# Weights of the score maxima: one 128-column tile per row half in place of two 64-column tiles

## The chip, the cores and the metric

The kernel runs on one core of a Trainium2 chip. The metric is the device time of one execution in microseconds (us); three runs of the kernel before gave 3075.95, 3078.49 and 3078.8, median 3078.49. Engines are named as in the profile: PE is TensorE's matmul, PEld its weight load, DVE VectorE, ACT ScalarE, POOL GpSimd.

## The reference

Four layers follow one another on an input of shape (2, 256, 64, 64). The change lies in the first, an attention with four heads over 4096 positions for each of two images, so eight heads in all:

```python
qkv = jnp.einsum('oc,bct->bot', w_qkv, xn) + b_qkv[None, :, None]
q, k, v = jnp.split(qkv.reshape(b * NH, 3 * ch, t), 3, axis=1)        # ch = 64, t = 4096
w = jnp.einsum('bct,bcs->bts', q * scale, k * scale)
w = jax.nn.softmax(w.astype(jnp.float32), axis=-1).astype(qkv.dtype)
a = jnp.einsum('bts,bcs->bct', w, v).reshape(b, c, t)
```

A depthwise-convolution attention, a gating layer and a group normalisation over selected channels come after it; they are not touched.

## The kernel before

The attention layer runs 64 steps, eight blocks of 512 queries in each of eight heads. A step g walks over 32 chunks c of 128 keys. For each chunk TensorE makes the scores (`scores`, L1580, into `st`): four matmuls, two passes over a split into high and low bfloat16 parts, each pass as two tiles of 64 keys that lie side by side in the array's columns and contract over 128 rows. ScalarE takes the exponential (L682, into `prob`), and TensorE multiplies it into the values (`weighted_values`, L1590, into `pvo`), for the chunk two places earlier. GpSimd and VectorE add up the exponentials (L600, L960, L964).

The softmax needs the row maximum of step g + 1 before that step begins. So TensorE makes the scores of the next step once more, roughly, from the high parts alone (`unit`, L1559, into `mx[0]` and `mx[1]`), and VectorE takes the maximum over each result (`unit_max`, L940). A unit is 128 queries (s) by 1024 keys, and a step has 16 units. They are worked off in eight visits of two units each, at the chunks that the table `VISITS` names (c = 2, 6, 10, 13, 14, 19, 22, 25). The order on TensorE is thus written out by hand: scores, then a visit if the chunk has one, then the weighted values of two chunks before. In 63 steps there is a following step to prepare, which makes 504 visits; the 16 units of the first step are made ahead of the loop, in `prepare_first`.

In a unit the contraction has only 64 rows (DH = 64), so rows 0 to 63 of the array serve one block of 512 keys (`k_h1`, r = 0) and rows 64 to 127 the other (`k_hl`, r = 1); `q_hh` holds the queries twice, once on each half of the partitions. The stationary operand is the queries, the moving operand the keys. Before a unit TensorE waits for `mx_free`, with which VectorE hands back one of the two buffers; after it, `mx_ready` tells VectorE.

Of the kernel before, what the change touches and what calls it, by code (L numbers as in the profile page):

```python
# [18 lines left out]
P = 128  # L19
# [3 lines left out]
TB = 512  # L23
# [3 lines left out]
NH, DH = 4, 64  # L27
# [95 lines left out]
def build(nc, x, w_qkv_t, w_proj_t, vectors, w1_t, w_out_t, mlp_t, k_norm, rel_table, w2_qk, w2_v_t, w2_exp_t, out):  # L123
    ctx = ExitStack()
    with ctx:
# [47 lines left out]
        q_hh = early([P, RING * TB], BF16)  # L173
# [4 lines left out]
        k_hl, k_h1 = [[k_even[n], k_odd[n]] for n in range(2)]  # L178
# [99 lines left out]
        mx = [ctx.enter_context(nc.psum_tensor(f"mx{i}", [P, 2, TB], F32)) for i in range(2)]  # L278
# [133 lines left out]
        def q_block(g, first=0, n=TB):  # L412
            at = g % RING * TB + first
            return slice(at, at + n)
# [1024 lines left out]
        def _(pe):  # L1439
            def attention_layer():  # L1440
# [56 lines left out]
                def prepare_first():  # L1497

                    qk_biases(0)
                    pe.wait_ge(head_w_ready, 1)  # L1500
                    for i in range(NTB + LAG + 1):
                        if i < NTB:
                            if i >= 2:
                                pe.wait_ge(lo_done, (i - 1) * 2)
                            for k in range(KT):
                                last = pe.matmul(bank[i % 2], w_head[:, k, 0:2 * DH],
                                                 X[:, 0, k, i * TB:(i + 1) * TB], start=(k == 0), stop=(k == KT - 1))
                            last.then_inc(qk_ready, 1)
                        if i == 0:
                            pe.wait_ge(bqk_ready, 1)  # L1510
                            v_biases(0)
                        if i == 1:
                            out_bias(0)
                        if V_LAG <= i < NTB + V_LAG:
                            if i > V_LAG:
                                pe.wait_ge(v_copied, i - V_LAG)
                            else:
                                pe.wait_ge(o_copied, 1)
                                pe.wait_ge(pair_w_ready, 1)
                            make_values(0, i - V_LAG, pvo)  # L1520
                        for u in first_units(i):
                            if u % VISIT_UNITS == 0:
                                parts_done(min(i - 1, NTB))
                            unit(0, u)
                    pe.wait_ge(v_copied, NTB)
                    turn_max(0)
# [25 lines left out]
                def unit(g, u):  # L1552

                    hh, s, key_blocks = g // NTB, u % SUBS, u // SUBS
                    pe.wait_ge(mx_free, g * UNITS + (u + 1))
                    for half in range(2):
                        for r, k_hi in enumerate((k_h1, k_hl)):
                            rows, first = slice(r * DH, (r + 1) * DH), (2 * key_blocks + r) * TB
                            last = pe.matmul(mx[u % 2][half * DH:(half + 1) * DH, r, :],  # L1559
                                             q_hh[rows, q_block(g, s * P + half * DH, DH)],  # L1560
                                             k_hi[hh % 2][rows, first:first + TB], start=True, stop=True,
                                             tile_position=(r * DH, half * DH))
                    last.then_inc(mx_ready, 1)

                def turn_max(g):
# [47 lines left out]
                def step(hh, tb):  # L1613
# [4 lines left out]
                    def visit(c):  # L1618
                        for u in visit_of(hh, tb, c):
                            if c == min(VISITS) and v_first:  # L1620
                                pe.wait_ge(v_copied, (hh // V_HEADS + 1) * NTB)
                            if tb == NTB - 1 and u == 0:
                                parts_done((hh + 1) * NTB + NTB - 1)
                            if tb == NTB - 1 and u == UNITS - SUBS:
                                parts_done((hh + 1) * NTB + NTB)
                            unit(g + 1, u)
# [338 lines left out]
```

## Time and profile before

| what | value |
|---|---|
| time of the three runs, median | 3078.49 us |
| time of the profiled execution | 3076.08 us |
| span of the profiled execution, first to last instruction | 3074.3 us |
| PE busy | 2927.0 us, 95% |
| DVE busy | 2171.7 us, 71% |
| POOL busy | 1790.4 us, 58% |
| ACT busy | 1599.8 us, 52% |
| mean granted TensorE clock | 0.987 |

The profile is of one execution. Its busy time of PE counts every matmul from its start to a modelled end; matmuls follow each other more closely than they last, so the steps between starts tell more than the durations. Durations of matmuls of one kind can be compared among themselves: where a matmul is recorded as longer than its like, it stood waiting for its weights.

### The profile page before, as it was taken

The numbers are of one execution on the slowest core, as the hardware profiler recorded it, in microseconds if no ns is written. First come the engines' busy times: TensorE is split into PE (matmuls) and PEld (weight loads), VectorE is DVE, ScalarE is ACT, GpSimd is POOL, SyncE is SP. The second block draws the span as 40 slices with busy tenths as digits, with TensorE's granted clock in tenths as the row PEclk, the third lists the DMA queues.
The fourth block names the chain that finished last, engine by engine and source line by source line (L and its number), as shares of the span: only waits on it lengthen the run. The fifth ranks groups of instructions, "written<-read, shape, count | busy, mean of one in ns | idle before, by whom it ended". The sixth has DMA issues, their size and how long they took to land.

```text
span 3074.3 us, 65921 instructions
## 1 busy us (share of the span) xinstructions
PE 2927.0 (95%) x27966; PEld 1599.3 (52%) x27966; DVE 2171.7 (71%) x2692; ACT 1599.8 (52%) x2743; POOL 1790.4 (58%) x845
## 2 busy tenths in 40 slices
PE   5999999999999999999999999999999989999994
PEld 3455555565555555555555555555555553555454
DVE  5788888868777787578788886778777564424554
ACT  3566666656566666366566665666555513131241
POOL 3777777757677777377777776777777720000000
PEclk9999999999999999999999999999999999999997
DMA  3000000000000000000000000000000011000002
GB/s 124 1 1 1 1 1 1 1 1 1 1 1 1 1 1 1 1 1 1 1 1 1 1 1 1 1 1 1 17 12 3 1 20 25 3 2 12 0 1 109
DMA packets 6643, 28.04 MB, mean 9 GB/s; under 512 B 864, under 2 KB 2272, under 8 KB 4320
## 3 DMA queue, kind: packets, MB, share of 16 engines
q1 hardware_dynamic: 6368, 24.00, 2.5%
q8 instruction: 219, 3.59, 0.5%
q14 instruction: 56, 0.46, 0.1%
HBM read 15.61 MB, written 8.39 MB: 8 GB/s over the span
## 4 chain that ended last, share of the span: by engine, by line
PE 87%; ACT 6%; issue 3%; DVE 3%; POOL 1%; DMA 0%; SPq 0%; ACTq 0%; POOLq 0%; DVEq 0%
PE pvo L1590 27%; PE st L1580 26%; PE mx L1559 9%; PE misc L1547 3%; PE mx L1693 3%; ACT arena L631 3%; ACT arena L682 2%; PE mx L1857 1%; PE st L1693 1%; PE mx L1818 1%; PE st L1712 1%; PE mx L1712 1%; PE st L1609 1%; PE st L1780 1%; PE mx L1609 1%
## 5 line engine op out<-in xcount | busy, mean ns | idle before, releaser
L682 ACT ACTIVATE arena<-st 128x512 f32<-128x512 f32 x2048 | 1213.3, 596 | 889.3 <-PE st L1580 870.9
L600 POOL TENSOR_TENSOR arena<-arena 128x1024 f32<-128x1024 f32 x640 | 1512.0, 2363 | 88.5 <-ACT arena L682 41.7
L940 DVE TENSOR_REDUCE arena<-mx 128x1 f32<-128x1024 f32 x1024 | 1200.3, 1215 | 309.2 <-PE mx L1559 300.2
L1580 PE MATMUL st<-arena 128*64 128x512 bf16 x8192 | 1276.2, 380 | 15.1 <-ACT arena L682 14.4
L1590 PE MATMUL pvo<-arena 128*64 128x256 f32 x8192 | 1285.9, 385 | 1.5 <-ACT arena L682 1.4
L1590 PEld LDWEIGHTS pvo<-arena 128*64 128x64 f32 x8192 | 598.3, 136 | 416.8 <-issue 156.1
L1580 PEld LDWEIGHTS st<-arena 128*64 128x64 bf16 x8192 | 504.2, 110 | 379.8 <-ACT arena L682 70.5
L596 POOL TENSOR_TENSOR arena<-arena 128x1024 f32<-128x1024 f32 x64 | 151.1, 2361 | 597.2 <-ACT arena L682 597.2
L1559 PE MATMUL mx<-arena 64*64 64x512 bf16 x4096 | 323.6, 390 | 12.0 <-DVE arena L940 12.0
L618 POOL IOTA arena<- 128x256 f32 x1 | 0.3, 345 | 364.1 <-DVE X L1258 364.1
L1559 PEld LDWEIGHTS mx<-arena 64*64 64x64 bf16 x4096 | 74.8, 105 | 223.4 <-issue 135.6
L964 DVE TENSOR_TENSOR arena<-arena 128x1024 f32<-128x1024 f32 x128 | 159.6, 1247 | 31.3 <-ACT arena L682 22.2
L978 DVE RECIPROCAL misc<-misc 128x128 f32<-128x128 f32 x128 | 113.7, 934 | 75.4 <-PE misc L1600 75.4
L1693 PE MATMUL mx<-arena 32*32 32x512 f32 x2304 | 151.0, 608 | 14.3 <-DVE arena L1115 9.5
L919 DVE SCALAR_TENSOR_TENSOR arena<-misc,arena 64x512 bf16<-64x512 f32 x112 | 83.9, 749 | 79.4 <-ACT arena L631 77.6
L960 DVE TENSOR_TENSOR arena<-arena 128x1024 f32<-128x1024 f32 x64 | 105.5, 1649 | 19.7 <-ACT arena L682 19.4
L1693 PEld LDWEIGHTS mx<-arena 32*32 32x32 f32 x2304 | 87.9, 104 | 49.8 <-issue 17.5
L1547 PE MATMUL misc<-X,arena 128*64 128x512 f32 x448 | 108.5, 605 | 0.0
L603 POOL TENSOR_TENSOR arena<-arena 128x512 f32<-128x512 f32 x64 | 82.5, 1288 | 5.0
L637 ACT ACTIVATE arena<-arena 64x512 bf16<-64x512 bf16 x128 | 80.4, 628 | 3.2
L1693 PE MATMUL pvo<-arena 32*32 32x512 f32 x576 | 79.4, 622 | 0.0
L1693 PE MATMUL misc<-arena 32*32 32x512 f32 x576 | 79.3, 622 | 0.0
(268 smaller groups left out, 1992.6 us busy)
## 6 DMA issues: line engine op xcount, KB each, us to landing
X<-in_x SPq DMA_DIRECT2D x8, 1024.0 KB, 12.6
out<-X SPq DMA_DIRECT2D x8, 1024.0 KB, 9.2
arena<-in_rel_table SPq DMA_DIRECT2D x8, 364.5 KB, 5.5
arena<-in_w_qkv_t SPq DMA_DIRECT2D x1, 768.0 KB, 11.8
arena<-in_w_t SPq DMA_DIRECT2D x2, 288.0 KB, 3.3
arena<-in_w_t SPq DMA_DIRECT2D x1, 384.0 KB, 3.4
arena<-in_w_t SPq DMA_DIRECT2D x2, 192.0 KB, 3.1
arena<-in_w_proj_t SPq DMA_DIRECT2D x1, 256.0 KB, 12.0
```

The source lines that it names most:

```text
L596: pool.tensor_tensor(acc_pool[:, :, :], prob[:, 0, :, :], prob[:, 1, :, :], ALU.add).then_inc(pool_sums, 2)
L600: pool.tensor_tensor(acc_pool[:, :, :], acc_pool[:, :, :], prob[:, j % NBUF, :, :], ALU.add).then_inc(pool_sums, 1)
L682: act.activation(prob[:, j % NBUF, c % 2, :], st[:, c % 2, :], ACT.Exp, scale=SCALE0).then_inc(exp_done, 1)
L940: dve.tensor_reduce(part_max[:, u % SUBS, u // SUBS:u // SUBS + 1], mx[u % 2][:, :, :].rearrange("p r n -> p (r n)"), AX.X, ALU.max).then_ ...
L960: dve.tensor_tensor(acc_dve[:, :, :], prob[:, (j - 1) % NBUF, :, :], prob[:, j % NBUF, :, :], ALU.add).then_inc(dve_sums, 2)
L964: dve.tensor_tensor(acc_dve[:, :, :], acc_dve[:, :, :], prob[:, j % NBUF, :, :], ALU.add).then_inc(dve_sums, 1)
L978: dve.reciprocal(inv[:, cols], misc[:, cols]).then_inc(inv_ready, 1)
L1547: last = pe.matmul(misc[cols, :], w_head[:, k, cols], X[:, hh // NH, k, tb * TB:(tb + 1) * TB], start=(k == 0), stop=(k == KT - 1))
L1559: last = pe.matmul(mx[u % 2][half * DH:(half + 1) * DH, r, :], q_hh[rows, q_block(g, s * P + half * DH, DH)], k_hi[hh % 2][rows, first:fir ...
L1580: last = pe.matmul(st[half * DH:(half + 1) * DH, c % 2, :], k_side[par][:, first_key:first_key + DH], q_side[:, q_block(g)], start=(k_side ...
L1590: last = pe.matmul(pvo[half * DH:(half + 1) * DH, 0:QB], v_sb[:, c, h * DH:(h + 1) * DH], prob[:, j % NBUF, c % 2, half * QB:(half + 1) * QB],
L1693: last = pe.matmul(part[to:to + QR, :], diag[n % 2][src, k, t, :], H[src, k, i * ROWS + dy:(i + 1) * ROWS + dy, dx:dx + IMG], start=(t == ...
```

## The change

The two tiles of 64 query columns in a unit become one tile of 128. Before, a unit loads four weights of 64 rows by 64 columns, one for each quarter of the array, and runs four matmuls of 512 columns over them; each block of keys streams past twice, once for each half of the queries. After, it loads two weights of 64 rows by 128 columns and runs two matmuls. The result in `mx` is the same, element by element, and so are the buffers, the waits, the places of the visits and all other engines' programs.

```diff
                     hh, s, key_blocks = g // NTB, u % SUBS, u // SUBS
                     pe.wait_ge(mx_free, g * UNITS + (u + 1))
-                    for half in range(2):
-                        for r, k_hi in enumerate((k_h1, k_hl)):
-                            rows, first = slice(r * DH, (r + 1) * DH), (2 * key_blocks + r) * TB
-                            last = pe.matmul(mx[u % 2][half * DH:(half + 1) * DH, r, :],
-                                             q_hh[rows, q_block(g, s * P + half * DH, DH)],
-                                             k_hi[hh % 2][rows, first:first + TB], start=True, stop=True,
-                                             tile_position=(r * DH, half * DH))
+                    for r, k_hi in enumerate((k_h1, k_hl)):
+                        rows, first = slice(r * DH, (r + 1) * DH), (2 * key_blocks + r) * TB
+                        last = pe.matmul(mx[u % 2][:, r, :], q_hh[rows, q_block(g, s * P, P)],
+                                         k_hi[hh % 2][rows, first:first + TB], start=True, stop=True,
+                                         tile_position=(r * DH, 0))
                     last.then_inc(mx_ready, 1)
```

On TensorE, in the loop over the steps, the visit at c = 2 and its surroundings stand like this before (`st` scores, `mx` maxima, `pvo` weighted values; the shape is that of the result):

```order
L1590 MATMUL pvo<-arena 64x256 x2
L1580 MATMUL st<-arena 64x512 x4
L1590 MATMUL pvo<-arena 64x256 x2
L1580 MATMUL st<-arena 64x512 x4
L1559 MATMUL mx<-arena 64x512 x8
L1590 MATMUL pvo<-arena 64x256 x2
L1580 MATMUL st<-arena 64x512 x4
```

and like this after, where the lines have moved up by one or two:

```order
L1588 MATMUL pvo<-arena 64x256 x2
L1578 MATMUL st<-arena 64x512 x4
L1588 MATMUL pvo<-arena 64x256 x2
L1578 MATMUL st<-arena 64x512 x4
L1558 MATMUL mx<-arena 128x512 x4
L1588 MATMUL pvo<-arena 64x256 x2
L1578 MATMUL st<-arena 64x512 x4
```

Eight matmuls of a visit have become four of twice the width; nothing has changed place.

## Rows read from the trace of the kernel before

**Rows 1.** The page: busy time by engine, chain that ended last by engine, then line.

```profile
PE 2927.0 (95%) x27966; PEld 1599.3 (52%) x27966; DVE 2171.7 (71%) x2692; ACT 1599.8 (52%) x2743; POOL 1790.4 (58%) x845
...
PE 87%; ACT 6%; issue 3%; DVE 3%; POOL 1%; DMA 0%; SPq 0%; ACTq 0%; POOLq 0%; DVEq 0%
PE pvo L1590 27%; PE st L1580 26%; PE mx L1559 9%; PE misc L1547 3%; PE mx L1693 3%; ACT arena L631 3%; ACT arena L682 2%; PE mx L1857 1%; PE st L1693 1%; PE mx L1818 1%; PE st L1712 1%; PE mx L1712 1%; PE st L1609 1%; PE st L1780 1%; PE mx L1609 1%
```

**Rows 2.** The page's groups: busy us, mean ns of one, idle us before, releaser.

```profile
L940 DVE TENSOR_REDUCE arena<-mx 128x1 f32<-128x1024 f32 x1024 | 1200.3, 1215 | 309.2 <-PE mx L1559 300.2
...
L1559 PE MATMUL mx<-arena 64*64 64x512 bf16 x4096 | 323.6, 390 | 12.0 <-DVE arena L940 12.0
```

**Rows 3.** The chain that ended last around one visit: start us, us, what.

```profile
1000.20 0.43 PE st L1580 x4
1000.64 0.56 PE mx L1559 x8
1001.19 0.58 PE pvo L1590 x4
1001.77 0.43 PE st L1580 x4
1002.21 0.43 PE pvo L1590 x4
```

**Rows 4.** Timeline of the same visit, PE, pair by pair: start us, us, what.

```profile
1000.25 0.39 PE L1580 MATMUL st<-arena 128*64 128x512 bf16 x2
1000.57 0.41 PE L1559 MATMUL mx<-arena 64*64 64x512 bf16 x4
...
1000.81 0.39 PE L1559 MATMUL mx<-arena 64*64 64x512 bf16 x4
1001.12 0.44 PE L1590 MATMUL pvo<-arena 128*64 128x256 f32 x2
...
1001.39 0.39 PE L1590 MATMUL pvo<-arena 128*64 128x256 f32 x2
1001.60 0.39 PE L1580 MATMUL st<-arena 128*64 128x512 bf16 x2
```

**Rows 5.** This visit: L1559, then L1590's first and second pair; ns min/median/max.

```profile
L1559 PEld LDWEIGHTS mx<-arena x8: 103/104/106, 1000.6 to 1000.6; 64*64 64x64 bf16 x8
L1559 PE MATMUL mx<-arena x8: 376/388/400, 1000.6 to 1000.8; 64*64 64x512 bf16 x8
...
L1590 PE MATMUL pvo<-arena x2: 430/430/430, 1001.1 to 1001.1; 128*64 128x256 f32 x2
...
L1590 PE MATMUL pvo<-arena x2: 379/379/379, 1001.4 to 1001.4; 128*64 128x256 f32 x2
```

**Rows 6.** Line L1763 of the second layer, 64 rows by 128 columns: ns min/median/max.

```profile
L1763 PEld LDWEIGHTS st<-arena x64: 182/184/187, 2591.5 to 2791.4; 64*128 64x128 f32 x64
L1763 PE MATMUL st<-arena x64: 589/641/694, 2591.5 to 2791.8; 64*128 64x512 f32 x64
```

**Rows 7.** Timeline of L1763 and its neighbour L1768, PE: start us, us, what.

```profile
2591.55 0.70 PE L1763 MATMUL st<-arena 64*128 64x512 f32 x2 [1.68 <-DVE arena L1221]
...
2592.08 0.59 PE L1763 MATMUL st<-arena 64*128 64x512 f32 x2
2592.60 0.70 PE L1768 MATMUL mx<-arena 128*128 128x512 f32 x1
```

**Rows 8.** Weight loads by shape, 1000 to 2000 us: busy us, mean ns, idle before.

```profile
L1590 PEld LDWEIGHTS pvo<-arena 128*64 128x64 f32 x3344 | 244.0, 136 | 170.1 <-issue 65.4 <-ACT arena L669 9.9 <-ACT arena L682 0.6
L1580 PEld LDWEIGHTS st<-arena 128*64 128x64 bf16 x3346 | 205.7, 110 | 155.4 <-ACT arena L682 28.8 <-issue 15.6
L1559 PEld LDWEIGHTS mx<-arena 64*64 64x64 bf16 x1672 | 30.2, 104 | 85.3 <-issue 54.1 <-DVE arena L940 31.3
...
L1568 PEld LDWEIGHTS misc<-arena 128*33 128x33 bf16 x104 | 8.0, 98 | 4.9
...
L1609 PEld LDWEIGHTS st<-arena 128*128 128x128 f32 x32 | 5.9, 190 | 7.5 <-issue 7.5
```

**Rows 9.** PE's waits, longest in total: us in total, times, longest us.

```profile
PE st L1580 <- ACT arena L682: 14.4, 63, 1.3
PE mx L1559 <- DVE arena L940: 12.0, 18, 1.2
```

## The prediction

> **What bounds the kernel now.** I read the page's busy times first, then the chain that ended last. TensorE is busy for 95% of the span and has 87% of the chain [rows 1]; the loop's own lines lead it, weighted values 27%, scores 26%, and the maxima, the line that changes, 9%. VectorE is at 71% and waits 300.2 us for the maxima, while TensorE waits for VectorE's maxima only 12.0 us in 18 places, and 14.4 us for ScalarE's exponentials [rows 2, 9]. So what a visit costs on TensorE is paid in full, nearly everywhere.
>
> Then I looked at what one visit costs. In the chain four matmuls of scores, or of weighted values, take 0.43 us, so 0.215 us for a pair that runs side by side. The eight of a visit take 0.56 and the four weighted values behind them 0.58, together 1.14 where two times 0.43 would be 0.86 [rows 3]: a visit costs 0.28 us beyond its streaming. The timeline shows where, as steps from start to start [rows 4]. The last pair of scores to the first four of the maxima: 0.32, which is 0.10 over a pair's step. First four to second four: 0.24, or 0.02 over. Second four to weighted values: 0.31, 0.10 over. The first pair of these to its second pair: 0.27, 0.05 over. The step after that is 0.21 again. The two 0.10 stand where the shape of the tiles changes (128 x 64 to 64 x 64 and back). The 0.02 and 0.05 stand in the first matmuls after each change, which are recorded longer than their like: 400 ns against 376 for the maxima, 430 against 379 for the weighted values [rows 5]. These wait for weights that could not be brought in during the matmul ahead. I call that the uncovered load; it is 24 ns and 51 ns.
>
> **The change, part by part.** It takes away half of line L1559's matmuls, 2048 of 4096, and half of its loads. That invites taking half of 323.6 us [rows 2] off, and this is the first thing to refuse: the four matmuls of a unit already run side by side, within 0.01 us of each other (0.41 us for four that last 0.40), and the step from four to four is that of a pair, 0.215, plus the 0.02 of weights [rows 4, 5]. A unit of two matmuls of 512 columns takes the same step, provided they also run side by side. The trace has this shape, 64 rows by 128 columns, in the second layer: two start together and both end within 0.70 us, and the next two follow at 0.53 [rows 7], although in f32. So streaming: 0. Issue: the four starts lie some 3 ns apart, so fewer instructions free nothing that is waited for: 0. The second unit's loads run while the first unit streams, as now; they have 0.2 us for it, and the longest load of any shape here takes 190 ns [rows 8]: 0.
>
> What is left is three terms per visit, times 504 visits of the loop (4096 matmuls are 512 visits; eight of those lie ahead of the loop, under other waits).
>
> Entry and exit. The shape still changes twice in each visit, now to 64 x 128 and back. From 64 x 128 to 128 x 128 the step is 0.52 us for an f32 matmul [rows 7] that would otherwise step at about 0.53 less its uncovered load of 0.105 (694 less 589 [rows 6]), hence 0.42 to 0.43: about 0.10 over, as now. What differs is that the change waits for the last matmul started, the fourth of four, some 10 ns behind the first; of two it is the second, some 7 ns behind if they start as pairs do here. I take 3 ns off, with 0 and 7 as ends: 504 x 3 ns = 1.5 us less, ends 0 and 3.5.
>
> The uncovered load at entry is the open term. No row here shows a bf16 load of 128 columns. The ends: nothing uncovered, as in all loads that run behind a matmul, so 24 ns less; or 105 ns, as the f32 load of just this shape has [rows 6], so 81 ns more. In time, 12.1 us less to 40.8 us more. Between them stand two readings. If volume counts, nothing changes: four loads of 64 x 64 bring the same 128 columns of queries for two row halves as two loads of 64 x 128, and the four were all in after 24 ns. If the columns of one load count, it doubles: in f32 the uncovered part is 51 ns for 64 columns [rows 5] and 105 for 128 [rows 6], so bf16 would go from 24 to about 49, 25 more. The loads' own records are f32 136 and 190 ns for 64 and 128 columns, 54 more; bf16 98 ns for 33 columns and 104 to 110 for 64, only 6 to 12 more for 31 columns [rows 8], so bf16 grows far less with width than f32. I take 24 ns, unchanged, since that is the row nearest in type, line and operand, and keep both ends.
>
> Beside this sum: the Trainium skill, "TensorE: Matmul & The Clock Gate", section "Weight-path perf modes — Fast Weight Load (FWL) and DoubleRow", has weights of 128 columns that are not FP32 read in four parts at once, about twice as fast where measured; and "TensorEngine Tiling (Array Packing)", section "Restrictions", says that column tiling switches this off, which the old form has and the new one has not. By it twice the columns at twice the speed would leave 24 ns, an estimate, and the sum would be the same; at the full four times it would be about 12 ns, which is the faster rival below. No row here can show it.
>
> The exit's uncovered load (51 ns) belongs to the weighted values, whose weights stay as they are: 0. VectorE gets a unit when its last matmul ends; that moves with the terms above, by at most tens of ns against a maximum of 1215 ns [rows 2]. Where TensorE waits for VectorE, in 18 places, a shorter visit gains nothing, which is too few to count. The other engines' programs and all transfers stay.
>
> **The sum.** 504 x (0 - 3 ns) = 1.5 us less. Against the profiled execution, 3076.1 - 1.5 = 3074.6 us. The median of the runs is 2.4 us above that execution, so I give 3077.0. A measurement of this kernel can tell about 0.2%, 6.2 us, from no change; that is 12 ns per visit.
>
> **Rivals.**
> First, slower: the uncovered load goes by the columns of a load and doubles. Per visit 25 - 3 = 22 ns, in all 11 us more: 3089.6. It is slower by over 0.2% from an uncovered load of some 39 ns on. For it: f32, where the uncovered part doubles exactly. Against it: the small growth of bf16 records with width. With f32's full 105 ns it would be 78 ns a visit, 39 us, 3118; against that stands that bf16's 64 columns already cost half of f32's. In a sentence by itself: the Trainium skill's section "LDWEIGHTS (loading the stationary operand)" on the same TensorE page has a load's time as its columns over 1.2 GHz, which for 64 more columns makes 53 ns, as an estimate 27 us in all; the f32 records agree (54 ns more), the bf16 ones do not (6 to 12 ns more for 31 columns).
>
> Second, faster: the wide bf16 load is quicker than four narrow ones, and half or all of the 24 ns goes. Per visit 12 + 3 = 15 ns, 7.6 us less, 3070.9; with all of it 27 ns, 13.6 us less, 3064.9. For it: one load per row half has less to fetch in turn than two. Against it: the four narrow loads start within 10 ns and last no longer than a lone one would, 103 to 106 ns [rows 5], so there is no sign that they hold each other up.
>
> Third, the change does not do what it says: the two row halves run one after the other in bf16. Then each of 1008 units takes a pair's step more, 0.215 us, 217 us in all: 3295. The f32 rows speak against it [rows 7].
>
> **How the numbers follow.** Forecast, uncovered load between 15 and 38 ns: 0.56. Slower by columns: 0.25. Faster: 0.17. One after the other: 0.02. So faster by over 0.2% has 0.17, within 0.2% 0.56, slower by over 0.2% 0.27. The range takes in the forecast, the half-hidden load of the faster rival (3070.9) and the doubled load (3089.6), each with some 1.5 to 2 us for the runs' own spread: 3069 to 3091. Outside lie a load hidden wholly, one near f32's price, and halves in turn, less than 0.2 together.
>
> **What would show it.** In the profile after, L1558 should have 2048 matmuls and 2048 loads. Side by side: two of a visit's matmuls start together, the next two about 0.24 us later. Entry and exit: 0.32 and 0.31 us from start to start as now, 0.10 over a pair's step. Uncovered load: the first pair's duration less the second's; 24 ns bears the forecast out, near 50 the slower rival, 12 or less the faster one. In the chain a visit with the weighted values behind it should again take 1.14 us. The forecast is wrong if any of these steps differs by over 12 ns, or if a new wait of TensorE for VectorE appears at L1558.

## The result, and the profile after

The changed kernel took 3069.67 us (median of 10 runs, 3067.98 to 3071.71), the kernel before 3077.84 us (10 runs, 3075.95 to 3078.96): a ratio of 0.9975, 95% interval 0.9966 to 0.9985, so 8.2 us or a quarter of a per cent faster. The profiled execution has a span of 3067.3 us against 3074.3.

The visit that answers to [rows 3] looks like this in the chain that ended last of the changed kernel (start us, us, what):

```profile
993.98 0.43 PE st L1578 x4
994.41 0.54 PE mx L1558 x4
994.95 0.58 PE pvo L1588 x4
995.53 0.43 PE st L1578 x4
```

Half the matmuls, and 0.54 us in place of 0.56: the visit with the weighted values behind it takes 1.12 us, before 1.14. The same visit in the timeline, PE, pair by pair, answers to [rows 4]:

```profile
994.02 0.38 PE L1578 MATMUL st<-arena 128*64 128x512 bf16 x2
994.34 0.39 PE L1558 MATMUL mx<-arena 64*128 64x512 bf16 x2
...
994.57 0.38 PE L1558 MATMUL mx<-arena 64*128 64x512 bf16 x2
994.88 0.44 PE L1588 MATMUL pvo<-arena 128*64 128x256 f32 x2
```

From scores to maxima 0.32 us as before, from first to second pair 0.23 where it was 0.24, from there to the weighted values 0.31. The two matmuls of a unit start within 4 ns of each other, so the row halves do run side by side. The difference sits in the loads and the first pair, as the durations of this visit and of the whole line show, which answer to [rows 5] and [rows 2]:

```profile
L1558 PEld LDWEIGHTS mx<-arena x4: 92/94/96, 994.3 to 994.4; 64*128 64x128 bf16 x4
L1558 PE MATMUL mx<-arena x4: 376/382/387, 994.3 to 994.6; 64*128 64x512 bf16 x4
```

```profile
L1558 PE MATMUL mx<-arena 64*128 64x512 bf16 x2048 | 313.0, 383 | 12.2 <-DVE arena L940 12.2
...
L1558 PEld LDWEIGHTS mx<-arena 64*128 64x128 bf16 x2048 | 59.2, 94 | 223.5 <-issue 171.5
```

The uncovered load, first pair less second, is 387 - 376 = 11 ns, where the four narrow tiles had 24. A load of 128 columns is recorded with 92 to 96 ns, shorter than one of 64 columns (103 to 106). The first weighted values behind the visit are as they were, 430 ns.

In nanoseconds, as medians of all visits of the trace from start to start: last scores to first maxima 309 before, 312 after; first to second unit 240 and 226.5; last maxima to weighted values 306 and 306, where the last maxima start 10 ns behind the first of their unit before and 3 ns after. That is 3 - 13.5 - 7 = -17.5, so 17.5 ns less per visit. A step of the loop went from 36.02 to 35.88 us, 0.14 us or eight times 17.5 ns. The last scores of the loop start at 2453.1 us in place of 2461.6 (same lines, first and last start):

```profile
L1578 PE MATMUL st<-arena x8192: 379/379/636, 83.0 to 2453.1; 128*64 128x512 bf16 x200
```

So the loop gave 8.5 us. The rest of the span, with the same code in both, took 612.7 us before and 614.2 after. In the two profiled executions its start had a mean granted clock of 0.98 before and 0.96 after, so mostly the upper of the two levels, 2.4 GHz (busy us by engine, PE first, then the clock, DMA share and GB/s):

```profile
2500.00:2660.00 160.00, 147.97 (x2526) 83.84 (x2527) 63.12 (x155) 45.66 (x82) 1.07 (x1) 0.98 0.12 17
```

```profile
2492.00:2652.00 160.00, 149.58 (x2523) 85.33 (x2524) 61.70 (x152) 44.21 (x80) 0.64 (x1) 0.96 0.12 17
```

These 1.5 us stand beside the change; the medians of ten runs, which differ by 8.2 us, hardly show them.

### The profile page after: what moved, and what is told of

Read it like the earlier page. It is cut to its first block, busy times and chain, and to the rows that moved or that the text cites. A ratio compares the mean times of both kernels' runs of the same rounds, so it can differ in the third digit from the quotient of the medians.

```text
span 3067.3 us, 61825 instructions
## 1 busy us (share of the span) xinstructions
PE 2922.7 (95%) x25918; PEld 1587.3 (52%) x25918; DVE 2175.9 (71%) x2692; ACT 1600.1 (52%) x2743; POOL 1790.0 (58%) x845
## 4 chain that ended last, share of the span: by engine, by line
PE 86%; ACT 6%; issue 3%; DVE 3%; POOL 1%; DMA 0%; SPq 0%; ACTq 0%; POOLq 0%; DVEq 0%
PE pvo L1588 27%; PE st L1578 26%; PE mx L1558 9%; PE misc L1547 3%; PE mx L1691 3%; ACT arena L631 3%; ACT arena L682 2%; PE mx L1855 1%; PE st L1691 1%; PE st L1710 1%; PE mx L1816 1%; PE mx L1710 1%; PE st L1607 1%; PE st L1778 1%; PE mx L1607 1%
## 5 line engine op out<-in xcount | busy, mean ns | idle before, releaser
L1558 PE MATMUL mx<-arena 64*128 64x512 bf16 x2048 | 313.0, 383 | 12.2 <-DVE arena L940 12.2
L1558 PEld LDWEIGHTS mx<-arena 64*128 64x128 bf16 x2048 | 59.2, 94 | 223.5 <-issue 171.5
L1547 PE MATMUL misc<-X,arena 128*64 128x512 f32 x448 | 108.5, 605 | 0.0
```

The lines of the kernel that those rows point to most:

```text
L1547: last = pe.matmul(misc[cols, :], w_head[:, k, cols], X[:, hh // NH, k, tb * TB:(tb + 1) * TB], start=(k == 0), stop=(k == KT - 1))
L1558: last = pe.matmul(mx[u % 2][:, r, :], q_hh[rows, q_block(g, s * P, P)], k_hi[hh % 2][rows, first:first + TB], start=True, stop=True, tile ...
```

## The experiments

Open after the result was why a load of twice the columns has less than half the uncovered part. Three theories: F, a bf16 load of exactly 128 columns takes a faster path and every other width goes by its columns; N, two loads are quicker than four, whatever their width (the reason that the faster rival gave); T, tiles over all 128 columns of the array load faster at any width. Three kernels vary the width alone. Beyond them, one kernel tests the reading of the 0.10 us at entry and exit, and two the 0.05 us behind the visit.

### 120 columns

```diff
...
-                    dve.tensor_reduce(part_max[:, u % SUBS, u // SUBS:u // SUBS + 1],
-                                      mx[u % 2][:, :, :].rearrange("p r n -> p (r n)"), AX.X, ALU.max).then_inc(mx_free, 1)
+                    dve.tensor_reduce(part_max[0:120, u % SUBS, u // SUBS:u // SUBS + 1],
+                                      mx[u % 2][0:120, :, :].rearrange("p r n -> p (r n)"), AX.X, ALU.max).then_inc(mx_free, 1)
...
-                        last = pe.matmul(mx[u % 2][:, r, :], q_hh[rows, q_block(g, s * P, P)],
+                        last = pe.matmul(mx[u % 2][0:120, r, :], q_hh[rows, q_block(g, s * P, 120)],
...
```

> The changed kernel with weights of 120 columns in place of 128 in each unit, still one tile per row half; the maxima of the last 8 queries of each group of 128 are left out and stand at 0. Read: the duration of the first pair of maxima in a visit less that of the second pair (the uncovered load), 11 ns with 128 columns and 24 ns with the four 64 x 64 tiles. Theory F (a load of exactly 128 bf16 columns takes a faster path, every other width goes by its columns): 120/64 x 24 = about 45 ns, so 34 ns more per visit, 504 visits, 17 us more than the changed kernel, about 3087. Theory N (two loads are quicker than four, whatever their width): 11 ns or a little less, time unchanged at about 3070. Theory T (tiles over all 128 columns load faster at any width): 10 ns, about 3070.

3083.76 us (10 runs), ratio to the kernel before 1.0023, interval 1.0014 to 1.0032. The first pair of a visit, by its line in that visit alone (ns min/median/max):

```profile
L1559 PEld LDWEIGHTS mx<-arena x4: 126/128/129, 1002.0 to 1002.0; 64*120 64x120 bf16 x4
L1559 PE MATMUL mx<-arena x2: 423/423/423, 1002.0 to 1002.0; 64*120 64x512 bf16 x2
```

423 less the 376 of covered ones is 47 ns, the step 36.15 us, 0.27 more than with 128 columns, eight times 34 ns. Theory F wanted 45 and 34 ns; N and T, which wanted 10 or 11 ns and a time of about 3070, fall. The time is 14.1 us over the changed kernel's where F had 17. In the two traces the steps of the loop differ by 15.0 us together. One step differs by 1.6 us less than the rest: it lies where the changed kernel's granted clock was 0.94 from 800 to 830 us, partly the lower level of 1.2 GHz, after 40 us in which TensorE was busy for 38.48, and this one's was 1.00, 2.4 GHz.

### 96 and 64 columns

The same edit with 96, and with 64.

> As the run with 120 columns, with 96; the maxima of the last 32 queries of each group of 128 are left out and stand at 0. Theory F: 96/64 x 24 = 36 ns uncovered, 25 ns more per visit than the changed kernel, 13 us, about 3082. Theory N: 11 ns or less, about 3070. Theory T: 8 ns, about 3069.

> The changed kernel with weights of 64 columns, so two 64 x 64 tiles and two loads per unit in place of the four of the kernel before; the maxima of the second 64 queries of each 128 are left out and stand at 0. Theory F: 24 ns uncovered as in the kernel before, about 3076. Theory N (two loads quicker than four): 11 ns or less, about 3069. Theory T: 24 ns, since the tiles are narrow again.

One run each: 3082.28 us and 3075.26 us. The line in one visit with 96 columns, and with 64:

```profile
L1559 PEld LDWEIGHTS mx<-arena x4: 116/118/120, 1001.1 to 1001.1; 64*96 64x96 bf16 x4
L1559 PE MATMUL mx<-arena x2: 413/413/413, 1001.1 to 1001.1; 64*96 64x512 bf16 x2
```

```profile
L1559 PEld LDWEIGHTS mx<-arena x4: 102/104/106, 1000.0 to 1000.0; 64*64 64x64 bf16 x4
L1559 PE MATMUL mx<-arena x4: 376/388/401, 1000.0 to 1000.2; 64*64 64x512 bf16 x4
```

| columns of a load, loads per unit | load's record | uncovered | step of the loop |
|---|---|---|---|
| 64, four (kernel before) | 103 to 106 ns | 24 ns | 36.02 us |
| 64, two | 102 to 106 | 25 | 35.97 |
| 96, two | 116 to 120 | 37 | 36.07 |
| 120, two | 126 to 129 | 47 | 36.15 |
| 128, two (changed kernel) | 92 to 96 | 11 | 35.88 |

From 64 to 120 columns the uncovered part grows by 22 ns for 56 columns, 0.4 ns each; at 128 it would be 50 and is 11. Two loads of 64 columns cost what four cost, so their number is nothing. The 0.05 us per step between the first two lines of the table is some 7 ns per visit: the later start of the fourth matmul, which two do not have. So of the 17.5 ns of a visit, 13.5 are the faster load and 7 the shorter row of starts; 3 go back at entry, where the first maxima start 312 ns behind the scores with 128 columns and 309 with any of the others.

The traces also hold what is different about this load: with each load they keep the pattern in which its weights were read. Each of the 2048 loads of 128 bf16 columns is recorded as four runs of 32 (`[32,1,4]`), those of 120, 96 and 64 columns as one run (`[120,1,1]`, `[96,1,1]`, `[64,1,1]`), and an f32 load of 128 columns as one run too (`[128,1,1]`).

### The maxima in the shape of their neighbours

```diff
-                    for r, k_hi in enumerate((k_h1, k_hl)):
...
+                    for half in range(2):
+                        last = pe.matmul(mx[u % 2][half * DH:(half + 1) * DH, 0, :],
+                                         q_hh[:, q_block(g, s * P + half * DH, DH)],
+                                         k_hl[hh % 2][:, 2 * key_blocks * TB:(2 * key_blocks + 1) * TB],
+                                         start=True, stop=True)
...
```

and the same once more for the second block of keys, into `mx[u % 2][..., 1, :]`.

> All maxima made in the shape of the neighbours, 128 rows by 64 columns, with the high and low part of the keys on the two row halves: four matmuls of 512 columns per unit, two side by side, so a unit streams for two pair steps in place of one. It measures what the two changes of shape cost. If they cost what was read off (0.10 us at entry and at exit, 0.05 for the weighted values' uncovered load, 0.01 for the maxima's), a visit loses 0.26 and gains 0.43 us of streaming, 0.17 us more, in 504 visits about 86 us more than the changed kernel: about 3156, and the first maxima of a visit step 0.21 us from the scores. If the 0.10 are no matter of shape but of the change of work, they stay, and the time is about 217 us more, 3287.

3163.71 us, one run. The chain around a visit (start us, us, what):

```profile
1008.32 0.22 PE mx L1557 x2
1008.53 0.22 PE mx L1562 x2
1008.75 0.22 PE mx L1557 x2
1008.97 0.22 PE mx L1562 x2
1009.18 0.43 PE pvo L1593 x4
1009.61 0.43 PE st L1583 x4
```

Every pair takes a plain step of 0.22 us, from the scores to the first maxima too, and the weighted values behind take 0.43, not 0.58. The 0.10 us at entry and exit and the uncovered loads are gone, so they do belong to the change of shape. A step of the loop is 37.28 us, 1.40 over the changed kernel's, 0.175 per visit where 0.17 was expected: 88 us in 504 visits. The remaining 6 us are in part the units ahead of the loop, whose first scores start at 86.5 us in place of 83.0. As a kernel it loses, since it streams twice.

### Scores instead of weighted values behind the maxima

```diff
-                        if c != 2 * PROJ_SLOT + 1:
+                        if c == min(VISITS):
                             visit(c)
...
                             weighted_values(g, c - 2)
+                        if c not in (min(VISITS), 2 * PROJ_SLOT + 1):
+                            visit(c)
```

> The changed kernel with the visits at chunks 6, 10, 14, 19, 22 and 25 behind the weighted values instead of ahead of them, so that scores (bf16 weights) and not weighted values (f32 weights) follow the maxima. If the uncovered load at the exit goes by the weights that come next, 51 ns becomes 24 ns, 27 ns less in 6 x 63 = 378 visits: 10 us less than the changed kernel, about 3060. If it goes by the shape left, 51 ns stays and the time is the same, about 3070. If VectorE's chain behind the last visit of a step, which comes 0.43 us later, has no room, a wait of TensorE at the turned maxima (L1566) eats up to 0.43 us per step, 27 us: about 3087.

3058.74 us (5 runs), ratio to the kernel before 0.9943, interval 0.9929 to 0.9956: the fastest kernel here, 10.9 us under the changed one where 10 were expected, a match that is in part luck, as shown below. The chain around a visit, and the first scores behind it:

```profile
1011.87 0.54 PE mx L1558 x4
1012.40 0.55 PE st L1578 x4
1012.96 0.43 PE pvo L1588 x4
```

```profile
L1578 PE MATMUL st<-arena x2: 404/404/404, 1012.3 to 1012.3; 128*64 128x512 bf16 x2
```

0.55 us stand where 0.58 stood, and the scores wait 404 - 379 = 25 ns for their weights where the weighted values waited 51. The step is 35.72 us, 0.16 less, six visits of 26 ns. The uncovered load goes by what is loaded next. No new wait at the turned maxima appeared.

The loops of the two traces differ by 12.7 us. This gain makes 8.4 of them, in the first seven heads; the other 4.3 come from the seven steps of the last head, 0.61 us each, mostly by another cause. There L1547 is missing, the visits at chunks 13 and 14 stand close together, and the first unit of the second waits for VectorE. The two units at chunk 14 of one such step, in the changed kernel:

```profile
2191.86 0.39 PE L1558 MATMUL mx<-arena 64*128 64x512 bf16 x2 [0.56 <-DVE arena L940]
2192.99 0.39 PE L1558 MATMUL mx<-arena 64*128 64x512 bf16 x2 [0.74 <-DVE arena L940]
```

With the second visit behind the weighted values, the wait of 0.56 us is gone in all seven steps and that of 0.74 stays: the waits at L1558 fall from 18 to 11, in total from 12.2 to 8.4 us.

### And the visit at chunk 13 behind the next head's parts

```diff
                         if c == 2 * PROJ_SLOT + 1:
-                            visit(c)
                             if makes_next(hh):
                                 for k in range(KT):
                                     next_parts(hh + 1, tb, k)
+                            visit(c)
```

> The kernel with most visits behind the weighted values, and besides the visit at chunk 13 behind the query and key parts of the next head (L1547, f32 weights of 64 columns) instead of ahead of them, so that at chunk 13 too scores follow the maxima. If the uncovered load goes by the weights that come next, 27 ns less in 56 visits, 1.5 us less than the kernel with most visits behind: about 3057. If the maxima of chunk 14 now stand too close behind those of chunk 13 for VectorE's 1.2 us for each (the matmuls of 1.87 us no longer lie between), TensorE waits for VectorE by up to 0.9 us per step, 50 us: up to 3107. Should the earlier L1547 let ScalarE begin its high parts sooner, up to 0.6 us per step comes off, 34 us: down to 3023.

3114.53 us (4 runs), ratio 1.0123, interval 1.0106 to 1.0140, 56 us over the run above. The timeline of PE and of DVE at chunks 13 and 14 (start us, us, what, idle before and releaser):

```profile
1005.12 0.61 PE L1558 MATMUL mx<-arena 64*128 64x512 bf16 x4
1005.65 0.62 PE L1578 MATMUL st<-arena 128*64 128x512 bf16 x4
1006.11 0.60 PE L1588 MATMUL pvo<-arena 128*64 128x256 f32 x4
1006.83 0.39 PE L1558 MATMUL mx<-arena 64*128 64x512 bf16 x2
1007.96 0.39 PE L1558 MATMUL mx<-arena 64*128 64x512 bf16 x2 [0.74 <-DVE arena L940]
```

```profile
1005.55 3.48 DVE L940 TENSOR_REDUCE arena<-mx 128x1 f32<-128x1024 f32 x3 [2.61 <-PE mx L1558]
```

and PE's waits, which answer to [rows 9]:

```profile
PE mx L1558 <- DVE arena L940: 49.7, 67, 1.2
```

The second named outcome, and 7.5 us beyond its upper end of 3107: with the 1.87 us of L1547 no longer between the two visits, VectorE has not handed back the buffer, and at chunk 14 TensorE takes 1.13 us from unit to unit in place of 0.23. The expected 0.9 us per step is this part alone; the first unit of that visit also starts late, 0.72 us behind the first weighted values where other visits take 0.53, so a step is 1.08 us longer than in the run above. ScalarE's earlier start gave nothing that shows beside it. The order of the kernel before hides VectorE's work there. The trace before had this case already: in the seven steps of the last head, without L1547, the two units at chunk 14 start 1.13 us apart.

## Why the prediction was right, and where it was not

The measured 3069.67 us lies in the range, near its lower end; the forecast of 3077.0, within 0.2% of no change, was the likeliest of the cases and is not what came. The measured ratio is 0.25% below one, with an interval that reaches to either side of 0.2%. What came is the size of the faster rival, which had a chance of 0.17; by the prediction's own signs, 11 ns uncovered ("12 or less the faster one") and a step from unit to unit 13.5 ns shorter (over 12), the forecast itself was wrong. That the time lies in the range, by 0.7 us, is owed to the range's having been drawn out to that rival, and not to the forecast's sum.

- **Halving the matmuls brings no streaming time**: held. The step from pair to pair is 226.5 ns with 11 of them for weights, the same 0.215 us as for four.
- **The two row halves run side by side**: held, they start 3 ns apart; the third rival is out.
- **Shape changes stay, at about 0.10 us each**: held, 312 and 306 ns from start to start; that they are changes of shape was shown by the kernel without them.
- **Entry and exit, 3 ns less, ends 0 and 7**: measured 3 more at entry and 7 less by the shorter row of starts, together 4 less.
- **The uncovered load at entry stays at 24 ns**: this is the term that was mis-sized. It is 11 ns, 13 less per visit, 6.6 us in all. The argument by volume, that the same weights arrive in the same time, was wrong: 64 columns cost 25 ns whether two loads or four bring them, and 120 columns, with a little less volume than the four, cost 47. Nor did the doubling by columns hold at 128, though it holds from 64 to 120.
- **The faster rival** had the size right (12 ns, 3070.9 us) and the reason wrong. Number of loads was its mechanism, and the run with two narrow loads refutes it: 25 ns.
- **Nothing else waits longer**: held. TensorE's wait for VectorE's maxima is 12.2 us, before 12.0.

The trace of before had no bf16 load of 128 columns, so its rows could only bound the term. The faster path was what a rule of the Trainium skill had: in "TensorE: Matmul & The Clock Gate", section "Weight-path perf modes — Fast Weight Load (FWL) and DoubleRow", loads of 128 columns that are not FP32 are read in four parts at once. The runs agree with it: the loads of 128 columns are recorded as four runs of 32, and those of 120 columns and of f32 are not. Of the two gains named there, about two as measured and four as theory (stated for fp8), the uncovered part is nearer the four: 11 ns in place of the 50 that the column rate gives. At twice, the rule left the 24 ns of the forecast; at four times it gave the 12 ns that the prediction set down beside the faster rival.

## What to carry to other kernels

Narrow tiles that already run side by side are not made cheaper by being merged; look at the step from start to start before counting matmuls. What a merge can change is the first load after a change of tile shape, which nothing covers: give it bf16 weights of exactly 128 columns if the shape allows, and let the work behind a change of shape begin with the cheaper load (here letting scores instead of weighted values follow the maxima gave 8.4 us in the first seven heads, about what the merge gave in the whole loop). Before an order is changed for tens of nanoseconds, check which work the old order had between two uses of a buffer, and look for a stretch of the trace that runs without it, as the last head's steps did here.

## What the runs showed of the hardware that was not expected

A load of 120 bf16 columns is recorded with 126 to 129 ns and leaves 47 uncovered; one of 128 columns takes 92 to 96 and leaves 11. Eight columns more are 34 ns cheaper per change of shape. The one is recorded as read in four runs of 32, the other in a single run. Whether other widths share the faster path was tried only at 64, 96 and 120, which do not.
